# Two-layer graph attention kernel: a reordered front, layer change, penalty order and end

## The edit

It does the following.
- Front: the load of x for batch 3 is issued once the first norm's moments are merged; the small parameters are loaded after batch 7 instead of batch 2. On DVE, penalty(0) comes before the copy of f (features(0)), the moments of batch 2 after feature_rows(0), those of batch 3 after the first two leaky calls of batch 0 instead of before them, and penalty(1) before feature_rows(1). On POOL, the load of adj 2 comes before deviation(2), that of adj 3 after remainders(1), and remainders(2) before deviation(4).
- Layer change: on POOL, high_low(2) moves behind normalise(19); on TensorE the transposes of batch 19 move behind weigh1(0); on ACT outputs(15) moves to the end of step u = 0, and the checks of adj (watch) run one batch earlier.
- Grouped turns: products makes all sixteen penalty matmuls of a batch first, in one turn, and then the twelve float32r matmuls. They wait for both leaky sums of the batch before instead of one.
- End: odd and flag are made before the last two results, weigh1 of batch 15 becomes weigh_last, which leaves its four row chunks one after another in banks 0 to 3, and the last result is added and stored in four parts.
- The branch that is not taken here loops over the kinds.

```diff
@@ sync
             for b in range(B):
+                if b >= 3:
+                    sp.wait_ge(mv, b - 2 if b == 3 else b - RING + 1)
                 if b >= RING:
-                    sp.wait_ge(mv, b - RING + 1)
                     sp.wait_ge(x_in[b % RING], 16 * (b // RING))
                 sp.dma_start(batch_rows(b), dram_batch(x_rows, b)).then_inc(x_in[b % RING], 16)
-                if b == 2:
+                if b == 7:
...
-            for b in range(B):
+            for b in range(B - 1):
...
+            for ci in range(C):
+                sp.wait_ge(last_sb, ci + 1)
+                sp.dma_start(out_rows[:, B - 1, ci, :], res[:, 1, ci, :]).then_inc(stored[1], 16)
@@ gpsimd
             remainders(0)
+            load_adj(2)
             deviation(2)
-            load_adj(2)
-            load_adj(3)
             for s in range(-1, 2 * B):
                 t, u = s, s - B
-                if has(t + 1) and t > 0:
+                if has(t + 1) and t > 1:
                     remainders(t + 1)
-                if u >= 0 and has(u + 2):
+                if u > 0 and has(u + 2):
                     high_low(u + 2)
                 if u < 0 and s + 3 >= EARLY:
                     normalise(s + 3)
+                if t == 0:
+                    remainders(2)
...
                 if t == -1:
                     remainders(1)
+                    load_adj(3)
                 if s == B:
                     normalise(s + 3)
+                    high_low(2)
@@ vector
+            def last_result(ci):
+                dve.wait_ge(o_last, ci + 1)
+                if ci == 0:
+                    dve.wait_ge(base_sb, B)
+                    dve.wait_ge(stored[1], 16 * (B // 2 - 1))
+                nc.vector.tensor_tensor(res[:, 1, ci, :], ps[:, ci, 0:D], base[:, 1, ci, :], ALU.add).then_inc(last_sb, 1)
...
             merge(1)
-            moments(2)
-            merge(2)
+            penalty(0)
             features(0)
             normalise_early(1)
             feature_rows(0)
-            penalty(0)
+            moments(2)
+            merge(2)
...
-                if s < B:
+                if s == 0:
+                    moments(3)
+                    merge(3)
+                elif 0 < s < B:
                     for n in due(s, 4):
                         moments(n)
...
                     leaky(t, 2)
+                if t == 0:
+                    penalty(1)
...
-                if s <= B:
+                if s == 0:
+                    moments(4)
+                if 0 <= s <= B:
                     merge(due(s, 4)[-1])
...
+                if t == 1:
+                    penalty(2)
                 if t in (0, 1):
-                    penalty(t + 1)
                     scale_h(t)
...
-            result(B - 2)
-            result(B - 1)
-
             dve.wait_ge(watched, 2 * B)
             nc.vector.tensor_reduce(odd[:, :], excess[:, :], AX.X, ALU.max).then_inc(odd_sb, 1)
+            result(B - 2)
             dve.wait_ge(flag_ps, 1)
             nc.vector.tensor_scalar(flag[:, :], psT[0:1, 0:1], 0.0, None, ALU.is_gt).then_inc(flag_sb, 1)
+            for ci in range(C):
+                last_result(ci)
@@ scalar
-                if has(t - 2):
+                if has(t - 2) and t <= B:
                     outputs(t - 2)
...
-                if u in (-2, -1, 1):
+                if u in (-2, -1):
                     high(u + 2)
...
-                if has(u - 1):
-                    watch(u - 1, 1)
-                if has(u) and u < B - 1:
-                    watch(u, 0)
-                if u >= 0 and u != 1 and has(u + 2):
+                if has(u + 1):
+                    watch(u + 1, 0)
+                    watch(u + 1, 1)
+                if u >= 0 and has(u + 2):
                     high(u + 2)
+                if u == 0:
+                    outputs(B - 1)
...
-            watch(B - 1, 0)
-            watch(B - 1, 1)
@@ tensor
             def penalise(bank, penalty, cj):
                 for ci in range(C):
-                    last = nc.tensor.matmul(ps[:, bank, ci * P:(ci + 1) * P], penalty[:, ci, cj * P:(cj + 1) * P],
-                                            ident_bf[:, :], start=False, stop=ci == C - 1, skip_group_check=True)
-                return last
+                    nc.tensor.matmul(ps[:, bank, ci * P:(ci + 1) * P], penalty[:, ci, cj * P:(cj + 1) * P],
+                                     ident_bf[:, :], start=ci == 0, stop=False, skip_group_check=True)
...
-                if b >= 1:
-                    pe.wait_ge(leaky1, 2 * (b - 1) + pair + 1)
+                    else:
+                        pe.wait_ge(leaky1, 2 * b)
+                    for c in range(C):
+                        penalise(c, pen[:, q, :, :], c)
                 for c in (2 * pair, 2 * pair + 1):
                     for left, right in ((0, 0), (0, 1), (1, 0)):
-                        nc.tensor.matmul(ps[:, c, :], ah_parts[:, q, left, c * P:(c + 1) * P], h_parts[:, q, right, :],
-                                         start=(left == right == 0), stop=False, skip_group_check=True)
-                    last = penalise(c, pen[:, q, :, :], c)
+                        last = nc.tensor.matmul(ps[:, c, :], ah_parts[:, q, left, c * P:(c + 1) * P],
+                                                h_parts[:, q, right, :], start=False, stop=(left == 1),
+                                                skip_group_check=True)
                 last.then_inc(e_ps, 1)
...
+            def weigh_last():
+
+                b = B - 1
+                pe.wait_ge(leaky1, 2 * B)
+                for pair in range(2):
+                    pe.wait_ge(prob1, 2 * b + pair + 1)
+                    for ci in range(C):
+                        for c in (2 * pair, 2 * pair + 1):
+                            last = nc.tensor.matmul(ps[:, ci, 0:D], prob[:, b % 2, c, ci * P:(ci + 1) * P],
+                                                    h2[:, b % 4, c, :], start=c == 0, stop=c == C - 1,
+                                                    skip_group_check=True)
+                        if pair:
+                            last.then_inc(o_last, 1)
...
-                if B < s < 2 * B - 2:
+                if B + 1 < s < 2 * B - 2:
                     rows_to_columns(s + 2)
-                if has(u - 1):
+                if has(u - 1) and u < B:
                     weigh1(u - 1)
-
+                if s == B + 1:
+                    rows_to_columns(s + 2)
             pe.wait_ge(odd_sb, 1)
             nc.tensor.matmul(psT[0:1, 0:1], odd[:, :], ones[:, :], start=True, stop=True).then_inc(flag_ps, 1)
+            pe.wait_ge(h2_sb, B)
+            weigh_last()
```

More of the change, by code:

```diff
@@ L144, in build @@
             "h2_sb pen1 base_sb watched odd_sb flag_ps flag_sb")
-        h_high, h_low, ahT1, ah_high, ah_low, e_ps, relu1, leaky1, prob1, o_ps1, res_sb = sems(
-            "h_high h_low ahT1 ah_high ah_low e_ps relu1 leaky1 prob1 o_ps1 res_sb")
+        h_high, h_low, ahT1, ah_high, ah_low, e_ps, relu1, leaky1, prob1, o_ps1, o_last, last_sb, res_sb = sems(
+            "h_high h_low ahT1 ah_high ah_low e_ps relu1 leaky1 prob1 o_ps1 o_last last_sb res_sb")
         stored = [sem(f"stored{q}") for q in range(2)]
@@ L151, in build @@
             "g_turn g_adj g_bn g_mv g_ve g_rstd g_xn g_h2 g_base")
-        g_xT, g_hT, g_pen, g_ahT, g_e, g_relu, g_leaky, g_prob, g_o, g_res, g_stored = sems(
-            "g_xT g_hT g_pen g_ahT g_e g_relu g_leaky g_prob g_o g_res g_stored")
+        g_xT, g_hT, g_pen, g_ahT, g_e, g_relu, g_leaky, g_prob, g_weighed, g_o, g_res, g_stored = sems(
+            "g_xT g_hT g_pen g_ahT g_e g_relu g_leaky g_prob g_weighed g_o g_res g_stored")
         g_codes, g_pens = codes[:, 0, :, :], [codes[:, 1 + k, :, :] for k in range(KINDS)]
         WEIGHTS, PARAMS, CONSTS = 3, 5, 7
+        STORES = (B // 2, B // 2 - 1 + C)
         block = ctx.enter_context(nc.Block())
@@ L186, in _ @@
                 sp.dma_start(dram_batch(out_rows, b), res[:, b % 2, :, :]).then_inc(stored[b % 2], 16)
+            for ci in range(C):
+                sp.wait_ge(last_sb, ci + 1)
+                sp.dma_start(out_rows[:, B - 1, ci, :], res[:, 1, ci, :]).then_inc(stored[1], 16)
             sp.wait_ge(flag_sb, 1)
             with sp.If(sp.value_load(flag[0:1, 0:1], min_val=0, max_val=1) > 0):
-                for q in range(2):
-                    sp.wait_ge(stored[q], 16 * (B // 2))
+                sp.wait_ge(stored[0], 16 * STORES[0])
+                sp.wait_ge(stored[1], 16 * STORES[1])
                 sp.sem_inc(g_turn, 1)
@@ L333, in _ @@
                     high_low(u + 2)
-                if t == 0:
+                if t == B - 4:
                     pool.wait_ge(params_in, 16 * PARAMS)
@@ L697, in _ @@
                         act.wait_ge(g_leaky, KINDS * n + k + 1)
-                        nc.scalar.activation(prob[:, k % 2, :, :], logit[:, :, :], ACT.Sigmoid,
```

(22 more changed lines are left out.)

## What the kernel has to compute

```python
def L0(h, adj, W, a):                      # input h, (B, N, D)
    h = h @ W
    e = leaky_relu((h @ a1)[:, :, None] + (h @ a2)[:, None, :], 0.2)
    att = softmax(where(adj > 0, e, NEG_BIG), axis=1)
    return elu(att @ h)

def L1(h, adj, a0, a1, a2, a3, bias):
    e_k = leaky(einsum('bid,bjd->bij', h * a_k[:, 0], h))      # k = 0..3
    alpha = where(adj == 1, e_0, neg_inf)                      # adj == 2, 3, 4 take e_1, e_2, e_3
    return einsum('bij,bjd->bid', sigmoid(alpha), h) + bias

h = maximum(layernorm(x), 0);  x = x + L0(h, adj, W, a)
h = maximum(layernorm(x), 0);  x = x + L1(h, adj, a0, a1, a2, a3, bias)
```

## Where the time went without the edit

| | us |
|---|---|
| time, median of 3 (range) | 274.1 (273.17 to 274.82) |
| time of the profiled execution | 274.5 |
| span of the profiled execution | 272.8 |
| PE busy / DVE / ACT / POOL | 254.4 / 208.1 / 210.6 / 210.8 |
| weigh1, L809 (512 matmuls), busy | 60.1 |
| products, L794 (192 matmuls), busy | 60.3 |

### Profiler output for the unedited kernel

The page is one execution under the profiler, slowest core; times in us unless marked ns, Lnnn a source line. Parts: engine busy times, 40 slices in busy tenths (PEclk is TensorE's granted clock), DMA queues, the critical chain, the costliest instruction groups (busy, mean ns, idle before and its releaser), DMA issues.

```text
span 272.8 us, 6821 instructions
## 1 busy us (share of the span) xinstructions
PE 254.4 (93%) x2385; PEld 227.9 (84%) x2385; DVE 208.1 (76%) x607; ACT 210.6 (77%) x373; POOL 210.8 (77%) x359
## 2 busy tenths in 40 slices
PE   8876999999999999998996999999999999999990
PEld 8766999999999999998785788888888888888880
DVE  2857788888888888889992889988987777687331
ACT  2157788888888888888586999888888988888870
POOL 6579599999999998888849998888888988755110
PEclk9997999999999999999999999999999999999997
DMA  6999757666665541000000001111111011111121
GB/s 136 188 240 191 127 108 115 118 117 104 100 109 71 73 67 29 0 4 1 2 0 0 2 1 42 38 41 38 42 38 38 3 41 41 38 41 38 41 77 43
DMA packets 26532, 17.37 MB, mean 64 GB/s; under 512 B 1664, under 2 KB 26496, under 8 KB 26496
## 3 DMA queue, kind: packets, MB, share of 16 engines
q0 software_dynamic: 8448, 8.39, 21.2%
q1 hardware_dynamic: 17616, 8.46, 11.3%
q10 hardware_dynamic: 432, 0.07, 0.2%
HBM read 21.11 MB, written 4.19 MB: 93 GB/s over the span
## 4 chain that ended last, share of the span: by engine, by line
PE 80%; DVE 6%; DMA 4%; issue 3%; POOL 2%; ACT 2%; SPq 2%; DVEq 0%; POOLq 0%
PE ps L809 21%; PE ps L769 17%; PE ps L794 16%; PE ps L738 6%; PE ps L777 5%; PE ps L756 5%; PE ps L722 5%; PE ps L758 4%; DMA rows<-in_x_dram 4%; DVE logit L423 1%; DVE hn L417 1%; DVE stats L366 1%; SPq L179 1%; ACT prob L606 1%; DVE ahT L438 1%
## 5 line engine op out<-in xcount | busy, mean ns | idle before, releaser
L809 PE MATMUL ps<-h,prob 128*128 128x128 f32 x512 | 60.1, 276 | 0.8 <-issue 0.6
L769 PE MATMUL ps<-hn,prob 128*128 128x128 f32 x512 | 60.6, 277 | 0.0
L794 PE MATMUL ps<-h_parts,ah_parts 128*128 128x512 f32 x192 | 60.3, 422 | 0.2 <-DVE hn L417 0.2
L809 PEld LDWEIGHTS ps<-h,prob 128*128 128x128 f32 x512 | 58.4, 192 | 1.2 <-issue 0.7
L769 PEld LDWEIGHTS ps<-hn,prob 128*128 128x128 f32 x512 | 58.4, 192 | 0.0
L598 ACT ACTIVATE logit<-ps,f_cols 128x512 f32<-128x512 f32 x64 | 42.9, 696 | 16.8 <-PE ps L758 16.0
L258 POOL TENSOR_SCALAR xn<-rows,less_mean,rstd 128x128 f32<-128x128 f32 x120 | 52.7, 452 | 1.1 <-DVE h L448 1.0
L606 ACT ACTIVATE prob<-logit,neg_top 128x512 f32<-128x512 f32 x64 | 45.3, 751 | 3.5 <-DVE neg_top L423 3.5
L423 DVE CUSTOM_DVE_ANT_0 logit<-ps,logit 128x512 f32<-128x512 f32 x64 | 42.4, 684 | 5.7 <-ACT logit L598 5.6
L636 ACT ACTIVATE logit<-ps 128x1024 f32<-128x1024 f32 x32 | 32.5, 1024 | 18.3 <-PE ps L777 18.3
L453 DVE TENSOR_TENSOR logit<-ps,logit 128x1024 f32<-128x1024 f32 x32 | 38.0, 1208 | 9.2 <-ACT logit L636 9.0
(11 more groups left out here) (69 smaller groups left out, 405.4 us busy)
## 6 DMA issues: line engine op xcount, KB each, us to landing
codes<-in_adj_dram POOLq DMA_DIRECT2D x16, 512.0 KB, 5.9
rows<-in_x_dram SPq DMA_DIRECT2D x16, 256.0 KB, 4.4
out_dram<-res SPq DMA_DIRECT2D x16, 256.0 KB, 2.3
W_ext<-in_L_gnn_W_dram ACTq DMA_DIRECT2D x1, 64.0 KB, 2.9
gate<-in_L_gnn_a_dram SPq DMA_DIRECT2D x4, 0.5 KB, 6.6
bias_rows<-in_L_gnn_bias_dram SPq DMA_DIRECT2D x1, 64.0 KB, 9.0
a_cols<-in_L_gnn_a_dram ACTq DMA_DIRECT2D x2, 0.5 KB, 3.8
```

Of the source, the lines that this page charges most:

```text
L769: last = nc.tensor.matmul(psO[:, ci * D:(ci + 1) * D], prob[:, b % 2, c, ci * P:(ci + 1) * P], hn[:, c, :], start=(c == ci == 0), stop=(c ...
L794: nc.tensor.matmul(ps[:, c, :], ah_parts[:, q, left, c * P:(c + 1) * P], h_parts[:, q, right, :], start=(left == right == 0), stop=False, ...
L809: last = nc.tensor.matmul(out1(b)[:, ci * D:(ci + 1) * D], prob[:, b % 2, c, ci * P:(ci + 1) * P], h2[:, b % 4, c, :], start=(c == ci == 0 ...
```

## A guess before measuring

TensorE was taken to bound the kernel, almost never idle from 30 us on except at three places. Gains of 3.0 + 0.5 + 2.0 + 0 + 1.7 = 7.2 us took 274.1 to about 267.0 us, range 264.3 to 270.4.

## Timing with the edit

Change in run time: -3.7%.

The changed kernel takes 264.5 us (median; 263.5 to 264.7) against 274.5 us before in the same comparison: ratio 0.963, 95% interval 0.958 to 0.968. The span of the profiled execution falls from 272.8 to 262.6 us, by 10.2 us. The forecast was 267.0 us.

The account below looks back on a forecast made before the run.

Parts of the forecast that it names:

- Front: Start of the kernel: about 3.0 us of TensorE's 4.2 us of waits for a leaky and penalty(1) gained.
- Layer change: Between the layers: weigh1(0) fills TensorE's 2.2 us wait for POOL's third-norm rows of batch 19, about 2.0 us gained.
- Grouped turns: Second layer's products: same matmuls in another order, already following each other without idle time; gain counted as 0.
- The end: Last weighing to the kernel's end: idle time, last result and flag's chain together 1.7 us gained.
- idle time ahead of the last weighing: End: the 0.55 us goes, since ACT no longer has checks before the sigmoids.
- the shorter last addition: End: the last result shrinks from 0.69 us to about a quarter, 0.5 us gained.
- the flag's chain: End: the chain of the flag leaves the end of the kernel, about 0.6 us gained.
- The waits named in the forecast: Front: TensorE waited 2.0 us for the first leaky and 2.2 us for the penalty of batch 1.
- The clock term: Behind the front's idle time, granted clock 0.79 in 25 to 30 us: about half of 1.0 us loss, 0.5 us, may go.
- The way to the other side: Grouped products wait for both leaky sums, 0.6 us in 15 steps, 9 us, about 276 us; unlikely; chance of slower 0.03.

## Afterwards

### Why the prediction came out right, from a wrong sum

The forecast was 267.0 us with a range of 264.3 to 270.4; measured were 264.5 us. The direction and the places were right but for the grouped turns, which were held to be worth nothing. The sum of 7.2 us was made of one term more than twice too large and two far too small, against 10.2 us in the trace. That the time still lies in the range, 0.2 us from its lower end, is in part luck: 2.15 us too much for the front made up for nearly half of the 4.9 us missing elsewhere.

**The main causes.** About half of the 10.2 us come from two things. In each batch of the second layer TensorE does its bf16 penalty matmuls in one group and its float32r products in another (one turn), where it alternated between four groups of each (four turns): 3.3 us over a stretch of 14 batches. At the end the kernel no longer waits at the closing barrier while TensorE spends 3.9 us jumping over an untaken branch: 2.2 of the 3.3 us gained at the end, by runs with and without the short branch body. The layer change gives 2.25 us, the front 1.35 us.

**Grouped turns: forecast 0, measured 3.3 us.** The step that failed was: the same matmuls in another order, which already follow each other without idle time, so nothing is gained. TensorE was busy throughout in both kernels, yet a step fell from 7.92 to 7.73 us. With the grouping undone to four turns, penalties still first, the step was 7.96 us, and with two turns 7.81 us: 0.08 us for each further turn. Over the same stretch four turns took 3.2 us more than one, of the 3.3 us gained. A busy engine is not one at its peak: the idle time was on the weight-load side. In the kernel before, the load of the first penalty after each product group starts 0.28 us late, 64 times, 17.7 us in all, of which no more than the 3.3 us showed in the time. This line, on the page before, was the sign that was passed over:

```profile
L777 PEld LDWEIGHTS ps<-ident_bf,pen 128*128 128x128 bf16 x256 | 14.4, 98 | 17.7 <-issue 17.7
```

Steps do not sum to all of the stretch: the steady difference of 0.19 us makes 2.7 us over the 14 batches in it; the rest lies in its first and last steps. That the late loads are the cause fits the counts (none with one turn, one a batch with two, three with four, in the new order) but was not tested by itself, and what inside TensorE holds the load back is not shown. The Trainium skill (TensorE: Matmul & The Clock Gate, section Weight-path perf modes) says that 128 weights that are not FP32 load about twice as fast; the rows agree, 98 ns for the penalties' bf16 weights against 188 to 190 ns for those of the products, which the trace lists as f32. These load times are the same with one turn and with four, so they alone do not explain the cost of a turn.

**The end: forecast 1.7 us, measured 3.3 us.** 0.5 us came, as forecast, from the idle time ahead of the last weighing. The forecast then gave 0.5 us to the shorter last addition and 0.6 us to the flag's chain, 1.1 us together; measured were 2.77 us from the start of the last addition to the end. The step that failed: the stretch behind the last addition, 6.6 us, was never read, so its owner was missed. Before, SyncE was done at 269.5 us and POOL at 270.1 us, and TensorE reached the barrier only at 272.6 us, out of a compare-and-branch of 3.9 us. Three runs show what took this away. With the flag put back behind the last results the changed kernel lost nothing (263.1 us; the end 3.64 us behind the last addition's start, against 3.78 us), so with the short body the flag's chain was not worth its 0.6 us. With the branch body also written out the jump took 3.6 us and the end came 2.2 us later. The 0.7 us still gained then are the shorter last addition (0.4 us, near the 0.5 us forecast) and a jump that is 0.3 us shorter. With the body written out and the flag left early the time was that of the changed kernel, 264.5 us, since the jump then runs beside the last additions and stores. So the loop in code that never runs, which the forecast did not price at all, and the early flag each take the wait for the jump away. The loop alone does it better: the kernel with the short body and the flag last was the fastest of all, with a span of 261.2 us against 261.7 us in the changed kernel's one execution whose granted clock did not fall in the front. The Trainium skill (Runtime: NRT & Kernel Launch, Instruction fetch mechanics) says that a taken branch whose target lies outside the instructions at hand stalls until they are fetched. The durations fit, 0.37 us over the short body and 3.6 to 3.9 us over the long one, and a packet on an instruction queue moves during the long jump, but one moves behind the short jump too, and the trace does not say which engine it is for: it is not shown that a fetch makes the jump long.

**Layer change: forecast 2.0 us, measured 2.25 us.** Mechanism and size were right; about 0.4 us of it belongs to the grouped turns of the two batches in this stretch (two times 0.19 us), so its own part is near 1.9 us, an estimate. The wait of 2.2 us for POOL's rows of batch 19 became a wait of 0.4 us for ACT's sigmoids. With POOL's and TensorE's old order put back, the wait returned at 3.5 us and the kernel took 270.8 us: more than the gain. TensorE, idle from 143 to 146.4 us, was granted half its clock from within that stretch until past 152 us, which took the second layer's first weighing from 3.81 to 5.58 us, and ACT's new order does not fit POOL's old one (another 1.2 us of waiting).

**Front: forecast 3.0 us and 0.5 us of clock, measured 1.35 us.** The waits named in the forecast did shrink: the longest wait for a leaky fell from 2.0 to 1.1 us, that for the penalty from 2.2 us to none. The step that failed was to count most of that idle time as gained without asking what would end last next. The first leaky is 2.5 us earlier (14.73 for 17.19 us), but hn, the scaled result of batch 0 that TensorE needs next, only 1.5 us (21.57 for 23.06 us), and TensorE now waits 1.7 us for it. What ends last is now the norm of batch 2, whose moments the change moved back: POOL ends its rows at 17.4 us (17.0 before), and their transposes, which before started at 19.0 us behind the late leaky, now start at 17.4 us, as soon as the rows are there. From the transposes on nothing got faster: ACT, after 1.25 us of waiting for them, copies them at 18.13 us and only then does the last arguments and exponentials of batch 0, and hn comes 4.1 us behind the start of the transposes in both kernels. That these set hn is read from the trace and not tested by itself. What was tested and fell is that VectorE's moments of batch 4 held it up: with them moved behind hn, TensorE still waited 1.7 us for it. The clock term of 0.5 us failed too: the granted clock of 0.86 and 0.79 in the two windows from 20 to 30 us became 0.80 and 0.86, no gain.

**The way to the other side** (products now wait for both leaky sums, 0.6 us a step, 9 us in all) did not come: the changed kernel's trace lists no such wait of TensorE.

### What to carry to other kernels

- When TensorE is busy throughout, look at the idle time of its weight loads and at start-to-start times before pricing a reordering at zero: group matmuls of one type and weight kind, and count the turns.
- Read who reaches the closing barrier last. A branch body that is not run still costs the jump over it. Here a loop in that body took the cost away, and so did a condition known while the last work was still running; the loop with a late condition was the fastest.
- Removing a wait gives only the distance to the next thing that ends last; follow that second chain before counting.

### What the runs showed beside this

- The dip of the clock in the front comes and goes between executions of one kernel. Three of four executions of the changed kernel had a mean granted clock of 0.992 and spans of 262.5 to 262.8 us, the fourth 0.999 and 261.7 us. The run with the flag last had none in four executions (0.998 to 0.999); its windows of the same 10 us:

```profile
20.00:25.00 5.00, 3.29 (x44) 2.95 (x41) 4.50 (x22) 4.24 (x12) 3.85 (x10) 1.00 0.84 115
25.00:30.00 5.00, 4.95 (x53) 4.79 (x51) 3.76 (x13) 3.74 (x10) 4.78 (x9) 1.00 1.16 215
```

  TensorE was idle for about 1.7 us there in both, up to 22.4 us in the one and 22.6 us in the other, so that idle time alone does not decide it. What does is open.
- With the flag early, one of the last four stores' issues took 1.59 us on SyncE instead of 0.39 us, and the landings took 1.9 to 3.1 us; with the flag last they took 0.35 to 0.43 and 1.5 to 1.6 us. With four turns or with the moments moved, the flag early in both, one issue took 1.6 us as well; with two turns none did, but the landings took 1.9 to 3.4 us. The last weighing also ends 0.3 us later, counted from the start of the one before: the flag's matmul stands ahead of it (0.12 us), and the weighing takes 3.78 instead of 3.59 us. The early flag is thus not free: with it the stretch from the last weighing but one to the end is 11.3 us instead of 10.8 us. Why the issues and landings are slower is open.
